# Two v-bias matmuls of a batch as 32-row tiles of two row groups, issued first in the projection

## The edit

The three bias rows are written to `row_parts` twice, to partitions 0 to 2 and, by a second DMA, to partitions 32 to 34. In `project_v` the two bias matmuls read 32 partitions each, the first half partitions 0 to 31 and the second 32 to 63. They come first, one after the other, and start the accumulation in banks 0 and 1; the three matmuls of each half follow. The wait for `s_x1T` moves ahead of both. The other bias matmuls (first batch, output, combine) read partitions 0 to 31 alone.

```diff
-            sp.dma_start(row_parts[0:3, :], row_out).then_inc(l_rows, 16)
+            for h in range(2):
+                sp.dma_start(row_parts[h * ROW:h * ROW + 3, :], row_out).then_inc(l_rows, 16)
...
             def project_v(j, p, before):
 
+                wait(pe, s_x1T, before)
                 for h in range(2):
-                    if h == 1:
-                        wait(pe, s_x1T, before)
+                    rows = slice(h * ROW, (h + 1) * ROW)
+                    mm(bank[h][:, 0:CH], ones_bf[rows, :], row_parts[rows, ROW_V:ROW_V + CH], start=True, stop=False)
+                for h in range(2):
                     tile = slice(h * P, (h + 1) * P)
-                    mm(bank[h][:, 0:CH], x_hi[:, p, tile], vu_hi[:, 0:CH], start=True, stop=False)
+                    mm(bank[h][:, 0:CH], x_hi[:, p, tile], vu_hi[:, 0:CH], start=False, stop=False)
                     mm(bank[h][:, 0:CH], x_hi[:, p, tile], vu_lo[:, 0:CH], start=False, stop=False)
-                    mm(bank[h][:, 0:CH], x_lo[:, p, tile], vu_hi[:, 0:CH], start=False, stop=False)
-                    mm(bank[h][:, 0:CH], ones_bf[:, :], row_parts[:, ROW_V:ROW_V + CH],
-                       start=False, stop=True).then_inc(s_vps, 1)
+                    mm(bank[h][:, 0:CH], x_lo[:, p, tile], vu_hi[:, 0:CH], start=False,
+                       stop=True).then_inc(s_vps, 1)
...
-                        pe.wait_ge(l_rows, 16)
+                        pe.wait_ge(l_rows, 32)
...
-                            mm(bank[h][:, 0:CH], ones_bf[:, :], row_parts[:, ROW_V:ROW_V + CH],
+                            mm(bank[h][:, 0:CH], ones_bf[0:ROW, :], row_parts[0:ROW, ROW_V:ROW_V + CH],
                                start=False, stop=True).then_inc(s_vps, 1)
...
-                        final = mm(o, ones_bf[:, :], row_parts[:, ROW_O:ROW_O + D], start=False, stop=True)
+                        final = mm(o, ones_bf[0:ROW, :], row_parts[0:ROW, ROW_O:ROW_O + D], start=False, stop=True)
...
-                        final = mm(o, ones_bf[:, :], row_parts[:, ROW_C:ROW_C + D], start=False, stop=True)
+                        final = mm(o, ones_bf[0:ROW, :], row_parts[0:ROW, ROW_C:ROW_C + D], start=False, stop=True)
```

## The computation

```python
# x: (16, 256, 128); B = 16 batches, D1 = 384, H = 8 heads
u = silu(x @ u_w + u_b)
v = silu(x @ v_w + v_b)                     # the v_b here is the bias of this change
av = rfft(a, 512, axis=1)                   # a: Toeplitz coefficients of a small position network
tv = irfft(av * rfft(v, 512, axis=2))[:, :, :256]
x = layernorm(x + (u * tv) @ o_w + o_b)     # first half
# second half: soft mixture of 16 slots
o = q + mha(slot_query, x, x)               # dispatch
o = o + expert_ffn(layernorm(o))            # 16 experts
x = layernorm(x + mha(x, o, o))             # combine, with the bias c_bo at its end
```

## The kernel as it stood

| | before |
|---|---|
| median of three runs | 322.18 us |
| the profiled execution, its own time | 320.96 us |
| its span | 319.2 us |
| TensorE matmuls busy (PE) | 284.7 us, 89% |
| VectorE busy (DVE) | 255.0 us, 80% |
| ScalarE busy (ACT) | 163.8 us, 51% |
| GpSimd busy (POOL) | 181.1 us, 57% |
| share of the chain that ended last | PE 68%, DVE 14% |

### Profiler output for the unedited kernel

One profiled execution on the slowest core, in us unless ns is written; L12 is line 12 of the kernel. 1 busy time (PEld: TensorE's weight loads), 2 busy tenths in 40 slices (PEclk: granted clock), 3 DMA queues, 4 the chain that ended last, 5 costly groups with the idle time before them and its releaser, 6 DMA issues.

```text
span 319.2 us, 6957 instructions
## 1 busy us (share of the span) xinstructions
PE 284.7 (89%) x2033; PEld 245.6 (77%) x2033; DVE 255.0 (80%) x648; ACT 163.8 (51%) x389; POOL 181.1 (57%) x210
## 2 busy tenths in 40 slices
PE   1899899999999999999998799978898798888862
PEld 0757799999999999999997688854355687777751
DVE  2787899999989999899986657753562799999993
ACT  2221355555455555554545666760262556666644
POOL 2131788898888888988887200000102667777761
PEclk9999999999999999999999999999999999999998
DMA  7465014344333444343231036520000012112121
GB/s 240 158 170 220 0 33 150 142 127 147 109 99 127 142 148 143 120 148 120 74 119 43 10 100 196 166 84 0 2 2 0 0 50 64 60 60 65 66 86 49
DMA packets 18938, 30.64 MB, mean 96 GB/s; under 512 B 2467, under 2 KB 14886, under 8 KB 18918
## 3 DMA queue, kind: packets, MB, share of 16 engines
q1 hardware_dynamic: 18918, 30.39, 29.4%
HBM read 26.19 MB, written 4.20 MB: 95 GB/s over the span
## 4 chain that ended last, share of the span: by engine, by line
PE 68%; DVE 14%; issue 8%; POOL 5%; ACT 2%; DMA 1%; DVEq 1%; POOLq 0%; SPq 0%; ACTq 0%
PE bank L614 7%; PE bank L546 7%; PE bank L603 7%; PE bank L620 6%; PE bank L642 4%; PE bank L550 3%; PE bank L666 3%; DVE cmax L1410 2%; DVE shared L1421 2%; PE bank L734 2%; PE bank L654 2%; PE bank L591 2%; PE bank L474 2%; PE bank L592 2%; PE bank L590 2%
## 5 line engine op out<-in xcount | busy, mean ns | idle before, releaser
L1062 POOL TENSOR_TENSOR shared<-shared 128x768 f32<-128x768 f32 x16 | 29.4, 1839 | 10.6 <-DVE shared L1295 10.3
L1295 DVE TENSOR_TENSOR shared<-bank,A_i 128x384 f32<-128x384 f32 x64 | 32.6, 550 | 2.9 <-PE bank L550 2.4
L1056 POOL TENSOR_TENSOR shared<-shared 128x768 f32<-128x768 f32 x16 | 29.5, 1845 | 6.8 <-DVE shared L1254 6.5
L1295 DVE TENSOR_TENSOR shared<-bank,A_r 128x384 f32<-128x384 f32 x64 | 31.2, 551 | 0.3
L1064 POOL TENSOR_TENSOR shared<-shared 128x768 f32<-128x768 f32 x16 | 29.1, 1821 | 0.2
L614 PE MATMUL bank<-dft_i_sb,shared 128*128 128x128 f32 x192 | 25.4, 282 | 1.9 <-ACT shared L910 1.3
L603 PE MATMUL bank<-main_sb,shared 128*128 128x128 f32 x192 | 25.9, 280 | 1.1 <-POOL shared L1056 1.1
L614 PEld LDWEIGHTS bank<-dft_i_sb,shared 128*128 128x128 f32 x192 | 22.6, 191 | 3.6 <-issue 2.3
L1101 POOL TENSOR_TENSOR shared<-shared,crec 128x512 f32<-128x512 f32 x16 | 16.9, 1058 | 15.0 <-DVE crec L1439 15.0
L603 PEld LDWEIGHTS bank<-main_sb,shared 128*128 128x128 f32 x192 | 24.1, 192 | 1.7 <-POOL shared L1056 1.5
L1078 POOL TENSOR_TENSOR erstd<-eve,smalls 128x2 f32<-128x2 f32 x1 | 0.8, 799 | 42.4 <-DVE eve L1366 42.4
(11 more groups left out here) (204 smaller groups left out, 852.2 us busy)
## 6 DMA issues: line engine op xcount, KB each, us to landing
exp_sb<-experts SPq DMA_DIRECT2D x16, 768.0 KB, 4.4
xT_sb<-xT SPq DMA_DIRECT2D x16, 128.0 KB, 2.2
x_sb<-x SPq DMA_DIRECT2D x16, 128.0 KB, 2.0
x_scratch<-x_sb SPq DMA_DIRECT2D x16, 128.0 KB, 1.7
tokens_in<-x_scratch SPq DMA_DIRECT2D x16, 128.0 KB, 2.1
x_sb<-x_scratch SPq DMA_DIRECT2D x16, 128.0 KB, 2.0
out<-shared SPq DMA_DIRECT2D x16, 128.0 KB, 1.7
shared<-bias SPq DMA_DIRECT2D x4, 256.0 KB, 2.6
```

Source lines behind the costliest of these rows:

```text
L1056: tt(g_sb[:, :, :, :].rearrange("p c h n -> p c (h n)"), y_sb[:, :, :, :].rearrange("p c h n -> p c (h n)"), u_sb[:, pb, :, :], ALU.mult). ...
L1062: tt(Y_r[:, :, :], rr[:, :, :], ii[:, :, :], ALU.subtract).then_inc(s_Y, 1)
L1295: last = tt(o[:, q, :], bank[b + q][:, 0:CH], a[:, q, :], ALU.mult)
```

## A guess before measuring

TensorE was taken to bound each first-half step of 9.10 us; 0.30 us for shape changes against 0.18 us saved gave 0.12 us more a step, 1.8 us over 15 steps: 324.0 us, range 319.4 to 327.5.

## On the chip

Slower: a run takes 2.6% more time than it did.

With the change the kernel takes 329.50 us (median of six runs, 328.87 to 332.11), against 321.76 us for the kernel before in six runs (319.75 to 323.48). The ratio is 1.0265, with a 95% interval of 1.0209 to 1.0321: slower. The profiled execution took 329.1 us, with a span of 327.3 us against 319.2.

The account below looks back on a forecast made before the run.

Parts of the forecast that it names:

- the mechanism of the sum: First-half step: 0.30 us for shape changes against 0.18 us saved by overlap, 0.12 us more a step.
- 0.56 of the chances: Whole kernel: faster by over 0.5% 0.28, within 0.5% 0.28; slower by over 0.5% had 0.44.
- the price of a change: TensorE going between full matmuls and 32-row tiles: estimated 0.05 us each, from 0.07 us in the expert stage.
- the six changes of a step: Into and out of the v-bias pair and each of two output-bias matmuls: 0.05 us each, 0.30 us a step.
- The mark-down: Expert-stage price of 0.07 us a change, part of which may be other waits, taken as 0.05 us.
- two full output biases: Output group of a step before the change: each output-bias matmul was said to add only 0.06 us.
- busy all of the step: First half: TensorE busy all 9.10 us of a step, so its losses or gains go straight into the time.
- The saving by running side by side: Projection: if row-group tiles overlap, one of two v-bias matmuls vanishes, 0.18 us each, 2.6 us over 15 projections.
- Order and wait: Projection: the earlier wait for the copy out of bank 1 costs nothing; transposes end 2 us before it begins.
- the second DMA: Second write of the bias rows to row_parts: claimed to cost nothing.
- The combine stage cost nothing: Combine stage: its chain is VectorE's, so its bias tiles were claimed to cost nothing there.

## Afterwards

### Why the prediction was wrong

The prediction was 324.0 us, at most 327.5; the kernel takes 329.50 us. The direction and the mechanism of the sum, a price for each change of tile shape against a saving by overlap, were right, but 0.56 of the chances stood on faster or within 0.5%. One term, the price of a change, was far too small. (One product is off by rounding: 15 x 0.18 us is 2.7 us, not 2.6. It moves nothing.)

**The main cause.** TensorE loses time each time it goes from full matmuls to tiles of fewer rows and back, and the change makes it do so three times in each step of the first half, where TensorE sets the pace. A step went from 9.12 to 9.61 us, and 15 steps of 0.49 us are 7.3 of the 7.7 us between the medians. With the same tiles, but the two output-bias tiles next to each other, so that a step makes two visits and not three, the kernel took 324.23 us and 9.33 us a step. With only the output and combine biases as tiles and the projection as before, it took 327.24 us; with only the v biases as tiles, 322.32 us. On the chip of these three runs the kernel before took 320.91 us.

**The step that failed: the price of a change of shape.** The prediction read 0.07 us for each change in the expert stage (four full transposes between column tiles in 0.59 us, not 0.44), marked it down to 0.05 us, and had 0.30 us for the six changes of a step. Measured, the way in adds 0.09 us (two v-bias tiles of one row group take 0.43 us, two full v biases 0.34) and the way out 0.20 us (the full matmul behind takes 0.37 us, not 0.17): 0.29 us a visit, 0.15 us a change, three times what was taken. Most of the miss lies in the source: the change between column tiles and full matmuls cost 0.15 us a visit in the expert stage, that of row tiles 0.29 us. The mark-down did the rest. Without it the forecast would have been 3 x 0.15 - 0.18 = 0.27 us more a step, 326.2 us. The Trainium skill, TensorEngine Tiling (Array Packing), section Key Properties, says that changing the tiling mode, and not just the tile, drains TensorE. These runs agree that the price hangs on the change: 64-row tiles cost the same (329.40 us, 9.61 us a step), and a second tile of the same shape, next to the first, pays no second way in or out. That it is a drain they don't show.

**What softened it.** Three visits at 0.29 us would be 0.87 us a step. The overlap gave back 0.16 us. About 0.18 us more was lost in the kernel before already, around its two full output biases, and this the prediction put at nothing. Behind the first, six matmuls took 0.72 us, and 0.67 us without a bias ahead: 0.05 us. Behind the second, the twelve of the inverse transform took 1.39, 1.47 or 1.54 us, 1.47 on average, and 1.34 us where no bias matmul stands ahead: 0.13 us. 0.87 - 0.16 - 0.18 is 0.53 us, near the 0.49 measured.

Of those 0.13 us, what is over 0.05 reads as a wait for ScalarE, though the profile names no cause (`issue`). The inverse transform may start only when the last activation of u is done. In the ten steps with 1.47 or 1.54 us, the first weight load of the inverse transform starts 0.12 us after that activation ends, whether the weight loader had been idle for 0.16 or for 0.09 us. With the change the activations end 0.46 to 0.54 us before that load in every step but the first and last, and the twelve matmuls take the same 1.53 us. The kernel before and, below it, after (u activations L910 and L912, weight loads of the inverse transform L614 and L616):

```profile
105.26 1.20 ACT L910 ACTIVATE shared<-bank,main_sb 128x256 f32<-128x256 f32 x3 [0.67 <-PE bank L592]
106.59 0.30 PEld L614 LDWEIGHTS bank<-dft_i_sb,shared 128*128 128x128 f32 x2 [0.16 <-issue]
...
100.55 1.20 ACT L912 ACTIVATE shared<-bank,main_sb 128x256 f32<-128x256 f32 x3 [0.59 <-PE bank L594]
102.29 1.41 PEld L616 LDWEIGHTS bank<-dft_i_sb,shared 128*128 128x128 f32 x12
```

By this reading TensorE, which the prediction had busy all of the step, had a small wait in it. The busy row doesn't show it, as the modelled end of the matmul ahead covers it, and it took up a part of the new cost.

**The saving by running side by side held.** The prediction gave one of the two v-bias matmuls, 0.18 us a step. With both tiles in one row group the kernel took 330.96 us and 0.16 us a step more. That agrees with the Trainium skill, TensorEngine Tiling (Array Packing), section Key Properties, which has different tiles execute loads and matmuls in parallel. But it is less than one visit costs, so even the pair alone loses: 0.11 us a step, 322.32 us against 320.91 on the same chip (ratio 1.0053, 1.0014 to 1.0092).

**Where the loss lies was not priced apart.** The prediction counted all six changes alike. The pair, with its overlap, costs 0.11 us a step; the two output biases 0.39 us. Those are lone tiles: each makes a visit of its own for 0.06 us of columns and has nothing to overlap with.

**Order and wait cost nothing, as predicted, and no cost of the second DMA is seen.** With full bias matmuls put first and the wait for bank 1 ahead of both, the kernel took 321.29 us, a ratio of 1.0002 (0.997 to 1.0034). Of TensorE's waits in the first 30 us none is put down to the transfer of the rows. Its weight loader stands idle 0.38 us ahead of the first batch's bias, with no cause named.

**The combine stage cost nothing, as predicted.** It has two such visits a batch too. From the first score matmul to the last it takes 55.6 us before and 55.7 after. TensorE's idle time ahead of the score matmuls (L799, after L801) took it up, 7.4 us before and 3.1 us after:

```profile
L799 PE MATMUL bank<-shared 128*128 128x256 f32 x64 | 17.6, 398 | 7.4 <-issue 2.6 <-DVE shared L1421 1.9 <-POOL shared L1085 1.6
...
L801 PE MATMUL bank<-shared 128*128 128x256 f32 x64 | 17.4, 395 | 3.1 <-ACT shared L977 1.1 <-POOL shared L1087 1.0 <-DVE shared L1423 0.8
```

But the reason given, that the chain there is VectorE's, holds only for the kernel before. In this stretch the chain has 29.6 us of VectorE and 6.6 of TensorE before, and 17.7 of VectorE and 26.6 of TensorE after; TensorE is now busy 52.8 of the 55.7 us, 48.4 before. The tiles used up more than half of the room there was.

**The spans** differ by 8.1 us in the profiled executions. Of that, 7.3 us are the steps. The first forward matmul came 1.1 us later (28.8 against 27.7 us). It came as late, at 28.8 us, in the kernel with only the output and combine biases as tiles, which has one DMA of the rows and the projection of before, so it is neither the second DMA nor the tiles of the projection. In the other kernels it came at 27.5 to 29.0 us; the cause was not traced. Between the last forward matmul and the expert stage 0.6 us is made up, and the last 0.3 us come after the last score matmul.

**What stays open.** The price is shown to hang on the change between the full array and row tiles. Whether it is the matmuls in flight that must leave first, or the next weights that can't be loaded ahead, is not told apart. The excess of 0.20 us on the way out is near the 0.19 us of a full weight load, and the load is seen to start late, but a late load is also seen ahead of full bfloat16 biases that pay nothing for it.

### What to carry to other kernels

Count the visits to a different tile shape, not the tiles: in a stream of full matmuls one visit cost 0.29 us here, as much as five full bfloat16 bias matmuls of 128 columns (0.06 us each), and two row groups side by side gave back only 0.16 us for 384 columns. A bias matmul padded with zero rows to the full array was cheaper (0.06 us) than its 32-row tile (0.16 us, and 0.19 us on what followed). If narrow tiles can't be avoided, put those of a step next to each other: that alone brought the kernel from 329.50 to 324.23 us, still 1.0098 times the kernel with full bias matmuls.

### What the runs showed of the hardware that was not expected

- A row-tiled matmul between full ones costs 0.09 us on the way in and 0.20 us on the way out at the full clock, for tiles of 32 and of 64 rows alike.
- The way out is charged to the full matmul that comes next, even in another group: the twelve of the inverse transform took 1.53 us behind a tile and 1.34 us behind full float32 matmuls. Behind a full bfloat16 bias of 128 columns they took 1.39 us in the steps in which the weight loader had not stood idle for ScalarE, 0.05 us over. Behind full v biases of 384 columns there was no such excess (0.17 us), and whether the 0.05 us are a price of the change of type was not tried.
- Two tiles of different row groups into different banks, 384 columns each, took 0.27 us together, against 0.43 us in one row group.
